# Layer 2 of the older chunk ahead of layer 0 of the new one in TensorE's order

**Profile.** The page is one execution under the profiler, slowest core; times in us unless marked ns, Lnnn a source line. Parts: engine busy times, 40 slices in busy tenths (PEclk is TensorE's granted clock), DMA queues, the critical chain, the costliest instruction groups (busy, mean ns, idle before and its releaser), DMA issues.

```text
span 1584.2 us, 23820 instructions
## 1 busy us (share of the span) xinstructions
PE 1155.5 (73%) x3593; PEld 563.5 (36%) x3594; DVE 1134.1 (72%) x3489; ACT 776.4 (49%) x2086; POOL 919.7 (58%) x966
## 2 busy tenths in 40 slices
PE   0014888778878878878878879888677977877775
PEld 0002433334434434434433434344333433433333
DVE  3807888777767777767777777677777777767765
ACT  2403555445545545545545545545454545445442
POOL 7534666657747737756757647657474647446420
PEclk9999655555555655555556655555665556556565
DMA  7871111411211111111111101102011101011110
GB/s 269 228 287 23 24 24 22 32 18 26 28 22 25 27 20 24 26 28 22 25 27 25 32 15 25 31 17 34 14 30 23 31 14 35 15 26 31 24 20 1
DMA packets 83746, 66.15 MB, mean 42 GB/s; under 512 B 60118, under 2 KB 66902, under 8 KB 82966
## 3 DMA queue, kind: packets, MB, share of 16 engines
q0 software_dynamic: 31232, 35.52, 12.6%
q1 hardware_dynamic: 51730, 24.05, 5.9%
q10 hardware_dynamic: 772, 6.47, 1.0%
HBM read 53.82 MB, written 18.04 MB: 45 GB/s over the span
## 4 chain that ended last, share of the span: by engine, by line
PE 22%; DVE 20%; issue 17%; POOL 13%; DMA 8%; DVEq 7%; ACT 4%; SPq 2%; POOLq 0%; ACTq 0%
POOL got L542 12%; PE p L771 8%; PE p_t L765 7%; DMA got<-bank,stage 5%; PE p L778 5%; DVE part L1186 4%; DVE keys L1138 3%; DVE keys L1144 2%; ACT keys_t L619 2%; DVEq L349 2%; DMA stage<-slot_rows 2%; PE p_s L788 1%; DVE held L1193 1%; DVE top L1112 1%; ACT neg L643 1%
## 5 line engine op out<-in xcount | busy, mean ns | idle before, releaser
L542 POOL DMA_INDIRECT got<-bank,stage x832 | 803.9, 966 | 539.9 <-issue 258.5
L771 PE MATMUL p<-keys_t,w_keys 128*81 128x512 f32 x480 | 460.5, 1061 | 4.0 <-ACT keys_t L619 1.8
L765 PE MATMUL p_t<-ident,keys 128*128 128x128 f32 x960 | 247.7, 408 | 175.3 <-DVE keys L1144 174.6
L1156 DVE SCALAR_TENSOR_TENSOR hid<-neg,coslopes,p 81x512 f32<-81x512 f32 x480 | 292.0, 608 | 104.0 <-ACT neg L643 55.8
L788 PEld LDWEIGHTS p_s<-w,hid 128*128 128x128 f32 x960 | 215.3, 293 | 321.1 <-issue 320.3
L778 PE MATMUL p<-hid,w 81*64 81x256 f32 x960 | 253.7, 626 | 7.5 <-DVE hid L1156 7.3
L765 PEld LDWEIGHTS p_t<-ident,keys 128*128 128x128 f32 x960 | 176.8, 222 | 194.1 <-DVE keys L1144 193.9
L643 ACT ACTIVATE neg<-p 81x512 f32<-81x512 f32 x240 | 141.7, 591 | 171.9 <-PE p L771 171.7
L788 PE MATMUL p_s<-w,hid 128*128 128x2 f32 x960 | 198.2, 311 | 31.1 <-DVE hid L1156 31.0
L619 ACT ACTIVATE keys_t<-p_t 128x512 f32<-128x512 f32 x240 | 143.1, 596 | 83.6 <-PE p_t L765 80.1
L614 ACT ACTIVATE held<-keys 128x256 f32 (+1 forms) x240 | 98.7, 411 | 157.2 <-DVE keys L1144 157.0
(11 more groups left out here) (165 smaller groups left out, 923.4 us busy)
## 6 DMA issues: line engine op xcount, KB each, us to landing
got<-bank,stage POOLq DMA_INDIRECT x832
bank<-main SPq DMA_DIRECT2D x2, 3104.0 KB
group_row<-sorted_rows SPq DMA_DIRECT2D x17, 204.0 KB
stage<-slot_rows SPq DMA_DIRECT2D x208, 2.0 KB
row_sb<-hist SPq DMA_DIRECT2D x4, 800.0 KB, 27.4
bank<-tag_table SPq DMA_DIRECT2D x1, 3125.0 KB
bank<-artist_table SPq DMA_DIRECT2D x1, 3125.0 KB
main<-tag_table ACTq DMA_DIRECT2D x1, 3104.0 KB
```

Of the source, the lines that this page charges most:

```text
L542: pool.indirect_dma_start(out=tile[k][:, t, :], out_offset=None, in_=bank, in_offset=bass.IndirectOffsetOnAxis(ap=by[k][:, t:t + 1].bitcas ...
L765: mm = pe.transpose(p_t[k][:, t * P:(t + 1) * P], keys[k][:, t, :], ident[:, :])
L771: pe.matmul(p_0[k][0:X0, :], w_keys[:, :], keys_t[k][:, :], start=False, stop=True, skip_group_check=True).then_inc(s_l0[k], 1)
L1156: dve.scalar_tensor_tensor(hid, neg, coslope, x, ALU.mult, ALU.add).then_inc(done, 1)
```

**Old kernel.**

- median of the runs: 1582.91 us
- profiled execution, its own time: 1586.25 us
- its span: 1584.2 us
- PE busy: 1155.5 us (73%)
- VectorE busy: 1134.1 us (72%)
- ScalarE busy: 776.4 us (49%)
- GpSimd busy: 919.7 us (58%)
- mean granted PE clock: 0.615 of full
- L771, layer 0: x480, 1061 ns each
- L643, ReLU of layer 0 on ScalarE: x240, 591 ns each
- L1138, fill from `got` (two in each loop chunk): x416, 278 ns each

**Computes.**

```python
keys = tag_table[hist_tags] + artist_table[hist_artists]        # E = 64
att_in = concatenate([qx, keys, qx - keys, qx * keys], axis=-1)
h = prelu(einsum('bti,oi->bto', att_in, att_w0) + att_b0, att_a0)
h = prelu(einsum('bti,oi->bto', h, att_w1) + att_b1, att_a1)
score = (einsum('bti,oi->bto', h, att_w2) + att_b2)[..., 0]
score = where(arange(T)[None, :] < seq_lengths[:, None], score, -1e9)
hist_att = einsum('bt,bte->be', softmax(score, axis=1), keys)
feat = concatenate([user_emb, q, target_artist_emb, hist_att], axis=1)
z = prelu(feat @ mlp_w0.T + mlp_b0, mlp_a0)
z = prelu(z @ mlp_w1.T + mlp_b1, mlp_a1)
return sigmoid((z @ mlp_w2.T + mlp_b2)[:, 0])
```

**Change tried.** In `step`, layer 2 of the older chunk is issued right behind its layer 1 and ahead of layer 0 of the new chunk. `group` has an order of its own for the first pass of each group, and it stays as it was. The other engines' programs are the same.

```diff
@@ -793,9 +793,8 @@
                 turn(k, i)
                 if before:
                     layer1(*before)
+                    layer2(*before)
                 layer0(k, i)
-                if before:
-                    layer2(*before)
```

**Effect.** Run time went up by 18.1%.

The changed kernel takes 1870.16 us (median of four runs, 1868.81 to 1870.94) against 1583.07 us of the kernel before, a ratio of 1.1808 with a 95% interval of 1.179 to 1.1826. It is 287 us slower; 344 us had been forecast (1,927 us, in a range of 1,835 to 1,985).

The account below looks back on a forecast made before the run. The tensor engine was taken to bound the loop; a pass would grow from 10.54 to about 14.0 us, 104 x 3.5 = 364 us, giving 1,947 us. Less some 20 us for clock, that made 1,927 us, range 1,835 to 1,985.

Parts of the forecast that it names:

- exposed wait for hid_1: Loop passes: without layer 0's 2.00 us of cover, TensorE idles until hid_1 is there, then runs layer 2, then layer 0.
- layer 2 about 0.9 us in series: Layer 2's own time in the new chain, about 0.9 us, counted within the 6.65 us of the first chunk.
- Three engines in one chain: The loop turns from PE work into one chain through three engines: about 14.0 us a pass against 10.54.
- Nearly all PE work: Loop pass before the change: nearly all of its 10.54 us is tensor engine work, at half the granted clock.
- the transposes and layer 1 would be hidden in the waits: Loop passes: transposes and layer 1 stay hidden in the waits for hid_1; no separate time was given for them.
- the time from the end of one PReLU to the end of the next: VectorE's two PReLUs in each chunk's chain: 2.51 us in one chunk and 2.95 in the other, from the old trace.
- the hand-over into layer 2: One of four hand-overs between engines in a loop pass, each allowed some 0.06 us.
- VectorE's order: VectorE's fixed order lengthens the chain: slot extraction lies between the PReLUs in one chunk, the softmax part in the other.
- The first pass of each group: It has its own order and is not touched, so only 104 passes (208 chunk steps) count.
- The higher clock: An idler TensorE may be granted more clock; only some 20 us were credited for it.
- The forecast's strongest way to another result: Idle time lifts the clock to full everywhere: 11.4 us a pass, about 1,675 us, about 1,580 with all; held very unlikely.

**Why the prediction was right in its direction and cause, and too high by 57 us.**

**The main cause is the exposed wait for hid_1.** hid_1 is what ScalarE's ReLU and VectorE's PReLU make of layer 1's output, and layer 2 reads it. The forecast was that TensorE would stand still for it, and it does: in the changed order TensorE issues layer 2 right behind layer 1 and waits until hid_1 is made, with layer 0 of the new chunk behind it in the queue. With a constant tile in place of hid_1, so that layer 2 waited for nothing, the changed order took 1650.3 us in place of 1870.2: 220 of the 287 us. The same constant tile in the old order took 1583.4 us against 1583.8 of the kernel before, so there the wait cost nothing. On the page, the idle time of TensorE ahead of layer 2 went from 31.1 to 314.7 us.

**The remaining 67 us go with layer 2's own time, now on the chain.** The loop's chain runs through fill, transposes, layer 1, layer 0 of chunk 0, PReLU, scores, weighing, `add_up` and the next fill. In the new order layer 2 lies in it, between layer 1 and layer 0 of chunk 0: the stretch from the transposes' start to layer 0's end was 4.94 us with the free layer 2 and 4.10 us before, and the whole pass 11.08 against 10.54. With the new order kept only in the step of chunk 1 and layer 2 free, the kernel took 1587.2 us: nearly nothing was left. That the rest lies in the step of chunk 0 is by difference; that step alone with a free layer 2 was not run. The forecast had this term (layer 2 about 0.9 us in series), but did not price it apart from the wait.

**Three engines in one chain: right.** It was said that the loop would turn from TensorE work into one chain through three engines, 14.0 us for a pass against 10.54. It measured 13.51 us, with 3.92 us of TensorE idle in it against 0.98. "Nearly all PE work" was too strong a reading of the pass before, though: 0.98 us of it was a wait for the keys, and in the step of chunk 1 this slack takes up part of the new wait. One sentence of the forecast is wrong as it stands: that the transposes and layer 1 would be hidden in the waits. The transposes are, but layer 1 (807.12 to 808.24 us) is itself the first part of the way from PReLU to PReLU, and TensorE's idle time ahead of it rose from 7.5 to 118.4 us. The sum did not suffer by it, as it took that way as a whole.

**The term that was mis-sized is the time from the end of one PReLU to the end of the next.** It was taken as 2.51 and 2.95 us from the old trace, and measured 2.12 and 2.64. The old stretches held waits of the old order. In the first, layer 1 had stood behind the transposes and started 0.44 us after the PReLU's end (717.92 to 718.36); now it starts after 0.05 us. In the second, ScalarE's copy of the transposed keys waited for the transposes, which ended at 723.01, and the exponential of the softmax behind the copy started 0.72 us after the PReLU's end; now the transposes are done long before, and it starts after 0.43 us. The two stretches are 0.70 us a pass shorter together; the hand-over into layer 2, 0.15 us where 0.06 had been allowed, gives 0.2 back. The difference of 0.5 us over 104 passes is 51 us, most of the miss.

**VectorE's order: half right, and the one change of it that was tried gained nothing.** The forecast had the slot extraction and the softmax part lengthen the two waits. For the extraction the trace does not show it: the ReLU of layer 1 ends at 808.67 us and the PReLU starts at 808.71, right when the extraction is through, so at most 0.04 us hang on it. For the softmax part it does: 0.56 us pass between the ReLU's end (815.17) and the PReLU. Yet with the PReLU put ahead of the weighing the kernel took 1878.5 us, no less than the changed one. That half of the pass fell from 7.02 to 6.50 us, but the weighing and the next fill came later in turn, so that the other half rose from 6.49 to 6.75 us, and the stretches between groups took 24 us more.

**The first pass of each group: code untouched, time not.** The forecast priced it at nothing. The stretches between groups took 395.4 us after and 406.9 before. Layer 2 of the last pass's chunk 0 is already done when its last layer 0 starts, and the way from there to the next group's first layer 0 is shorter (7.8 us before, 5.05 after). The way into the next loop holds the loop's first wait and is longer (14.36 before, 16.38 after). With the new order in the step of chunk 1 alone only the first of these showed (5.05 and 14.36), and the kernel took 1678.4 us; with it in the step of chunk 0 alone only the second (7.6 and 16.38), and it took 1770.6. These stretches, 365.5 against 435.5 us, are the greater part of the difference between the two.

**The higher clock: the forecast took off 20 us for it, and a third of that at most came.** The halves of a pass grew by 2.44 us (4.58 to 7.02) and 0.53 us (5.96 to 6.49). The loops hold 104 of the first and 88 of the second, which makes 300 us; they grew by 293. So some 7 us are left, and whether they are the clock's was not settled. The mean granted clock fell from 0.615 to 0.562 of full, though TensorE was less busy (64% against 73%), and a layer 0 matmul took 1070 ns against 1061. The forecast's strongest way to another result, a full clock everywhere through the idle time, did not happen; it would not have made up for the waits by the forecast's own sum (11.4 us a pass). The traces show the clock at two levels: a layer 0 pair takes 2.00 us in most passes, and the seven windows from 717 to 751 us of the kernel before all show a granted clock of 0.50; in a few passes it takes 1.06 us, as at 715.16 us of the kernel with chunk 1 alone, where 714.6 to 716.2 us show 1.00. The Trainium skill, "TensorE: Matmul & The Clock Gate", section "What's actually happening", gives the two levels as 1.2 and 2.4 GHz. The traces agree with a factor of two between them.

**What to carry to other kernels.**

On an engine that works through its queue in order, as TensorE's matmuls did here, an instruction whose operand comes back from other engines should have independent work between it and its producer; taking a cover of 2 us away from each of two steps cost 2.8 us a pass here (287 us over 104 passes), with not one instruction added. To price the removal of cover, follow the whole ring of dependencies anew, and take out of every stretch read from the old trace the waits that the old order put there. A wait that is cut in one half of a ring may come back in the other, as the earlier PReLU did, so both halves have to be summed, and the stretches outside the loop with them.

**What the runs showed of the hardware that was not expected.**

More idle time did not bring TensorE a higher clock. Over 850 to 944 us the windows show (stretch, us, busy us of TensorE, its weight loads, VectorE, ScalarE and GpSimd, granted clock, DMA share, GB/s), before and then after:

```profile
850.00:944.00 94.00, 73.37 (x238) 35.57 (x238) 70.28 (x214) 49.43 (x137) 54.12 (x58) 0.61 0.14 24
```

```profile
850.00:944.00 94.00, 65.28 (x201) 32.43 (x202) 56.07 (x165) 39.47 (x112) 55.39 (x58) 0.55 0.14 24
```

In the stretch with less TensorE work the granted clock is the lower one, 0.55 against 0.61. A shorter stretch of the kernel before, 824 to 829 us, with TensorE busy for 2.73 of 5.00 us, had shown the same: a granted clock of 0.50. What raised the clock where it was raised has not been tried here.
